# One wait for four scatters instead of a wait before each, in the filter stage of a graph layer

## The edit

GpSimd takes the step as the unit. It waits until the step is staged, until ScalarE has written its first column and until VectorE has written its last, raises the semaphore indirect_turn once, and issues the four scatters one behind the other. Before, each column had its own pair of waits and its own increment. The scatters, their order, their data and the semaphores that they raise are the same.

```diff
             def scatter(i):
-                for j in range(COLS):
-
-                    if j % STEP == 0:
-                        pool.wait_ge(w_act, upto(i, RING, j // STEP))
-                    else:
-                        pool.wait_ge(w_dve, upto(i, RING * (STEP - 1), j // STEP * (STEP - 1) + j % STEP - 1))
-                    pool.wait_ge(staged, upto(i, RING, j // STEP))
+                for c in range(RING):
+
+                    pool.wait_ge(staged, upto(i, RING, c))
+                    pool.wait_ge(w_act, upto(i, RING, c))
+                    pool.wait_ge(w_dve, upto(i, RING * (STEP - 1), c * (STEP - 1) + STEP - 2))
                     pool.sem_inc(indirect_turn, 1)
-                    place = bass.IndirectOffsetOnAxis(ap=idxst[:, j:j + 1], axis=0)
-                    g.indirect_dma_start(out=rec_dram, out_offset=place,
-                                         in_=ST[:, j, :], in_offset=None).then_inc(scattered[j // STEP], 16)
+                    for j in range(c * STEP, (c + 1) * STEP):
+                        place = bass.IndirectOffsetOnAxis(ap=idxst[:, j:j + 1], axis=0)
+                        g.indirect_dma_start(out=rec_dram, out_offset=place,
+                                             in_=ST[:, j, :], in_offset=None).then_inc(scattered[c], 16)
```

## The program it belongs to

```python
xs = x[:, :C] @ (W_in2f_s / np.sqrt(C))             # node table, with xv
h = shifted_softplus(f_ij @ Wf1 + bf1)              # 40000 x 128
W = (h @ Wf2 + bf2) * rcut_ij[:, None]              # the filters, 512 columns of them used
...
m_s = s2 * W[:, :2 * F]
m_v = (v2.reshape(e, 2 * F, 3) * W[:, 2 * F:4 * F, None]).reshape(e, 6 * F)
...
agg = jax.ops.segment_sum(x_ij, idx_i, num_segments=n)
...
x = x + gnn(xn, ...) + mix(xn, ...)
x = x + ffn(_layernorm(x), ...)
```

## Where the time went without the edit

| what | value |
|---|---|
| time, median of 3 runs | 1656.56 us (1655.95 to 1658.07) |
| profiled execution, its own time | 1659.97 us |
| its span in the profile | 1658.2 us |
| busy: PE, DVE, ACT, POOL | 92%, 70%, 49%, 54% |
| POOL, the 320 scatters (L549) | 315.3 us busy, 101.1 us idle before them |
| DMA, issue of a scatter to landing | 2.8 us |
| DVE waiting for a ring slot (L959) | 8.4 us in 6 waits |
| granted TensorE clock, 290 to 660 us | 1.00 |
| PE busy, 290 to 660 us | all of it |

### One profiled run, no edit

One profiled execution on the slowest core, in us unless ns is written; L12 is line 12 of the kernel. 1 busy time (PEld: TensorE's weight loads), 2 busy tenths in 40 slices (PEclk: granted clock), 3 DMA queues, 4 the chain that ended last, 5 costly groups with the idle time before them and its releaser, 6 DMA issues.

```text
span 1658.2 us, 18573 instructions
## 1 busy us (share of the span) xinstructions
PE 1520.2 (92%) x4917; PEld 804.2 (48%) x4917; DVE 1155.4 (70%) x2022; ACT 816.3 (49%) x1715; POOL 899.4 (54%) x789
## 2 busy tenths in 40 slices
PE   0889999999999999159999999999999998999998
PEld 0445533555555555124444444444444346768876
DVE  1776752776776776169999999999999956443332
ACT  0222213777777776056776666766667646100000
POOL 3000256777777777567788888888888604000000
PEclk9999999999999999679999999999999998999999
DMA  7200345555555555688888888888888930001002
GB/s 192 111 19 19 116 154 203 209 206 207 208 208 206 206 207 204 246 294 293 291 296 303 301 294 294 297 298 300 298 296 286 235 99 27 26 26 51 1 1 62
DMA packets 85674, 314.52 MB, mean 190 GB/s; under 512 B 14775, under 2 KB 15553, under 8 KB 74215
## 3 DMA queue, kind: packets, MB, share of 16 engines
q0 software_dynamic: 57120, 190.48, 33.4%
q1 hardware_dynamic: 28486, 123.25, 20.0%
HBM read 214.84 MB, written 98.84 MB: 189 GB/s over the span
## 4 chain that ended last, share of the span: by engine, by line
PE 86%; DVE 6%; DMA 4%; issue 2%; ACT 1%; POOL 1%; SPq 0%; POOLq 0%; DVEq 0%; ACTq 0%
PE PS L1418 19%; PE PS L1423 18%; PE PS L1385 15%; PE PS L1492 14%; PE PS L1266 5%; PE PS L1340 5%; PE PS L1332 2%; DMA X<-in_x 2%; PE PS L1362 2%; PE PS L1383 1%; DVE RR L932 1%; DMA edge_records<-RR 1%; POOL edge_records L549 1%; PE PS L1301 1%; PE PS L1532 1%
## 5 line engine op out<-in xcount | busy, mean ns | idle before, releaser
L564 POOL DMA_INDIRECT RR<-node_table,RR x352 | 498.7, 1417 | 135.8 <-issue 100.7
L710 ACT ACTIVATE RR<-RR 128x256 f32<-128x256 f32 x1056 | 431.0, 495 | 239.3 <-PE PS L1423 198.4
L1418 PE MATMUL PS<-RR 128*125 128x512 f32 x704 | 323.3, 602 | 63.3 <-DVE RR L1085 50.1
L549 POOL DMA_INDIRECT edge_records<-RR x320 | 315.3, 985 | 101.1 <-issue 56.2
L1423 PE MATMUL PS<-RR 128*125 128x512 f32 x704 | 316.5, 592 | 0.0
L1418 PEld LDWEIGHTS PS<-RR 128*125 128x125 f32 x704 | 126.4, 189 | 253.4 <-issue 253.3
L987 DVE TENSOR_TENSOR RR<-PS,RR 128x512 f32<-128x512 f32 x240 | 164.9, 689 | 114.0 <-PE PS L1385 114.0
L1423 PEld LDWEIGHTS PS<-RR 128*125 128x125 f32 x704 | 132.2, 188 | 169.9 <-issue 169.9
L1219 DVE SCALAR_TENSOR_TENSOR X<-PS,RR,X 125x512 f32<-125x512 f32 x80 | 59.8, 750 | 146.0 <-PE PS L1492 145.9
L1085 DVE TENSOR_TENSOR RR<-RR 128x1536 f32<-128x1536 f32 x88 | 154.0, 1750 | 0.0
L1385 PE MATMUL PS<-wf_high,h_high 128*128 128x512 f32 x320 | 149.9, 469 | 0.0
(11 more groups left out here) (249 smaller groups left out, 1898.1 us busy)
## 6 DMA issues: line engine op xcount, KB each, us to landing
RR<-edge_records SPq DMA_DIRECT2D x88, 1040.0 KB, 5.2
RR<-in_L_ffn_beta_w SPq DMA_DIRECT2D x8, 1024.0 KB, 9.2
RR<-in_L_ffn_expert_w SPq DMA_DIRECT2D x8, 1024.0 KB, 5.2
edge_records<-RR POOLq DMA_INDIRECT x352, 2.8
RR<-node_table,RR POOLq DMA_INDIRECT x352, 4.7
RR<-in_edge_attr POOLq DMA_DIRECT2D x1, 3120.0 KB, 10.0
node_table<-RR SPq DMA_DIRECT2D x10, 250.0 KB
out<-X SPq DMA_DIRECT2D x10, 250.0 KB
```

Of the source, the lines that this page charges most:

```text
L549: g.indirect_dma_start(out=rec_dram, out_offset=place, in_=ST[:, j, :], in_offset=None).then_inc(scattered[j // STEP], 16)
L564: g.indirect_dma_start(out=GB[:, q % GBS, t, 1:5, :].rearrange("p k n -> p (k n)"), out_offset=None, in_=tab_dram, in_offset=bass.Indirect ...
L710: last = a.activation(MB[:, q % MBS, t, k:k + 5:4, :], GB[:, q % GBS, t, 0:k + 3:k + 2, :], ACT.Copy, scale=RB[:, q % RBS, t, 4 * C + k:4 ...
L1418: te.matmul(PS[0:NT, b, :], OH[:, q % OHS, t, 0:NT], GB[:, q % GBS, t, 1:5, :].rearrange("p k n -> p (k n)"), start=(t == 0), stop=(t == T ...
```

## On the chip

The kernel needs nearly the same time, 0.20% more.

The kernel with the change takes 1660.09 us (median of 24 runs, 1657.90 to 1663.78), the kernel before 1656.90 us in the same sessions (24 runs, 1654.93 to 1658.57). The ratio is 1.0020 with a 95% interval of 1.0014 to 1.0026, which is +2.3 to +4.3 us: slower, by as much as the 0.2% that the chances are drawn at.

The account below looks back on a forecast made before the run. The prediction took GpSimd's scatters to bound the filter stage. No saving from removed waits, +3.1 us for the late start and +4.3 us for earlier collisions made +7.4 us, so 1664.0 us, range 1659.0 to 1666.5 us.

Parts of the forecast that it names:

- The main cause: Filter stage: GpSimd's 320 back-to-back scatters bound it, 5.10 us for a step of four against TensorE's 4.99 us.
- Waits that cost nothing: GpSimd's scatters: the removed waits and increments already cost nothing, so no saving was counted.
- the rival that the prediction named: GpSimd's scatters: fewer instructions shorten each period by 0.02 us, 6.4 us saved against 3.1 lost, about 1653.3 us; chance of faster 0.06.
- The late start: Start of the filter stage: first scatter waits for VectorE's fourth column, ninth scatter at 292.6 instead of 289.53 us, about +3.1 us.
- The second price: Late filter stage: the lag brings VectorE's ring waits with lengthened scatters 20 steps earlier, 0.21 us each, about +4.3 us.

## Afterwards

### Why the prediction was right in its cause and wrong in its size

**The main cause, right.** GpSimd bounds the filter stage, in which VectorE and ScalarE fill a ring of buffers and GpSimd scatters them to DRAM: it issues 320 scatters at 1.27 us each, 5.10 us for a step, where TensorE needs 4.99 us. It isn't kept waiting, except in the first two steps. The one joint wait of the first step takes away the time in which GpSimd used to scatter the first three columns while the fourth was computed. The lag was seen at the ninth scatter: 20.56 us after the stage's first staging in place of 16.89 us. A kernel with the joint wait in the first step alone measured the same loss (ratio 1.0015, against 1.0020 for the full change), and one with joint waits only from step 28 on measured none (1.0001). So the loss is made once, at the start: 3.67 us there, 2.6 us at the last scatter, 3.2 us (2.3 to 4.3) between the times.

**Waits that cost nothing, right.** The prediction counted no saving from 240 fewer groups of waits and increments. The scatter's median stayed 969 ns and its gap 0.30 us, and the rival that the prediction named, in which fewer instructions shorten each period by 0.02 us, fell: with joint waits in 52 of the steps the period is still 1.27 us.

**The late start, +3.1 us forecast, 3.67 us in the profile.** The prediction started the first scatter where the fourth starts today and added eight periods. Left out were 0.3 us by which the first scatter of the change is itself lengthened: it starts while VectorE subtracts two SBUF operands and takes 1.31 us. It also starts 0.4 us later after the first staging (10.04 us) than the fourth scatter did before (9.68 us). Against that, the about 0.1 us counted for a wait of the second step weren't needed.

**The second price, +4.3 us forecast, not paid: the step that failed.** The prediction said that the lag brings the locked state, in which VectorE waits in every step for a slot of the ring, 20 steps earlier, and that each such step costs 0.21 us since VectorE's subtraction then always meets the start of a scatter and lengthens it. The first half held: 28 ring waits in place of 6, the first at 535 us in place of 646 us. The second half did not. All the ring waits of the kernel before fell into the last iterations, which are written out for VectorE; the prediction took their spacing for the loop too. Of the 28, 20 fall into the loop. There VectorE starts the subtraction 0.97 to 1.07 us after the staging (its first copy of a step, the one that waits for the slot) and not 0.77 us, which is 0.04 to 0.17 us after the scatter's start, and the scatter takes 0.97 us. From 483 to 637 us the trace of the change has no lengthened scatter at all, so the price of a locked step in the loop was nothing. It even saved the collisions of the free drift: while VectorE doesn't wait for the ring, it repeats a step every 4.99 us and GpSimd every 5.10 us, so that their phases shift and a scatter is lengthened once in 40 us. Scatters after the ninth were lengthened by 3.8 us in all, against 4.9 us in the kernel before. 3.67 - 1.1 gives the 2.6 us by which the last scatter came later. The forecast sum was +7.4 us and the measured difference +3.2 us. The 4.3 us and this 1.1 us made it too high, and the late start was 0.6 us too low; that leaves 0.6 us, within the interval of the measurement. The measured 1660.09 us lies inside the predicted 1659.0 to 1666.5 us, but the sum in the middle of it rested on this term.

That the price was real and only its place was wrong is shown by two kernels. With VectorE's loop written out as well, the subtraction is 0.77 us after the staging in the locked steps, scatters are lengthened by 11.6 us in all against 4.1 us with the change alone, and the time is 1.0061 of the kernel before. With one operand of the subtraction taken from a zeroed bank of PSUM (this kernel leaves out the low part of the hidden layer and otherwise does the same work in the same order) no scatter takes over 979 ns, the last one is 4.0 us earlier than with the change, and the time is 0.9989 of the kernel before.

**What stays open.** The change's 24 runs spread over 5.9 us, those of before over 3.6 us. The margin of 0.04 us by which some subtractions miss a scatter is thin, and in some executions they could meet it; no profiled execution shows that. One long execution speaks against it: that of 1663.59 us, of the kernel with the joint wait in the first step alone, has the same stage as the change (last scatter 420.6 us after the first staging, no lengthened scatter from 483 to 637 us), and its time went after the last scatter, 970.6 us against 965.4 us. Why that later part varies isn't shown. Each kernel was profiled in one execution.

### What to carry to other kernels

Ask of an engine that runs back to back whether a coarser wait delays its first piece of work: later waits are free once it lags so far that the whole group is ready, but the first one moves its whole chain, and everything behind it, by the work that it used to do meanwhile. Such a saving of waits is worth nothing as long as the period is the same with and without them. And read a locked state only from iterations that are issued in the same way: here an instruction came 0.2 to 0.3 us later in the loop than in the same iterations written out, enough to change whether two engines collide in every step.

### What the runs showed of the hardware

- An indirect scatter of 128 records takes 0.97 us with 0.30 us between two of them, whether or not there are waits and increments in the gap.
- When such a scatter starts 0.02 to 0.31 us into a VectorE subtraction with two SBUF operands, which takes 0.68 us, it takes 1.22 to 1.50 us: it ends 1.51 to 1.53 us after the subtraction's start, wherever in that stretch it began. When it starts 0.55 us or more into the subtraction, or 0.04 us or more before it, it takes 0.97 us, and with one operand in PSUM it takes 0.97 us however they meet. This is read from all steps of the six traces.
- A scatter that had waited for its column started 0.8 to 0.9 us after VectorE's instruction had ended (with the change 279.79 + 0.69 = 280.48 us, start at 281.37 us), where a scatter that finds its columns ready follows the last one by 0.30 us. The kernel before paid this dead time in its first two steps, and the change pays it once.
